# Gated cross-attention with a mixture of experts: three scores at the head of a step, then both max products, the jobs and the fourth score

### What does this kernel compute?

```python
def _L0_xattn_ref(x, y, Wq, bq, Wk, bk, Wv, bv, W1, b1, W2, b2):
    q = (x @ Wq + bq).reshape(B, N, NUM_HEADS, HEAD_DIM)
    k = (y @ Wk + bk).reshape(B, M, NUM_HEADS, HEAD_DIM)
    v = (y @ Wv + bv).reshape(B, M, NUM_HEADS, HEAD_DIM)
    scores = jnp.einsum('bnhd,bmhd->bhnm', q, k) * scale
    attn = jax.nn.softmax(scores, axis=-1)
    out = jnp.einsum('bhnm,bmhd->bnhd', attn, v).reshape(B, N, IMAGE_DIM)
    h = jax.nn.relu(out @ W1 + b1)
    return h @ W2 + b2
...
x = x + jnp.tanh(g_xattn[0]) * _L0_xattn_ref(_layernorm(x, axis=-1), ctx_768, ...)
x = x + jnp.tanh(g_ffn[0]) * _L0_ffn_ref(_layernorm(x, axis=-1), ...)   # shared expert and top 2 of 8
```

### What was edited?

The third score of a step, `st(4m + 1)`, moves from behind the jobs to the head of the step; both max products stand between it and the jobs (before, one ahead and one behind them), and the fourth score that the step issues, `st(4m + 2)`, alone behind the jobs. The ring, ScalarE's and VectorE's order follow: ScalarE takes three exponentials ahead of the job, VectorE both reductions.

```diff
     for u, mt, _, jobs in steps:
         m = MT * u + mt
-        ring += [("st", idx) for idx in (4 * m - 1, 4 * m) if idx >= 0] + jobs + [("st", 4 * m + 1), ("st", 4 * m + 2)]
+        ring += [("st", idx) for idx in range(max(4 * m - 1, 0), 4 * m + 2)] + jobs + [("st", 4 * m + 2)]
...
                 if at > 0:
                     exp(at - 1)
                 exp(at)
+                exp(at + 1)
                 for job in jobs:
                     take(job)
-                exp(at + 1)
                 exp(at + 2)
...
                 if at > 0:
                     st(at - 1)
                 st(at)
-                for pair in chunk[0:1]:
+                st(at + 1)
+                for pair in chunk:
                     score(pair)
                 for job in jobs:
                     do(job)
-                for pair in chunk[1:2]:
-                    score(pair)
-                st(at + 1)
                 st(at + 2)
                 if at > 0:
                     pv(MT * u + mt - 1)
...
-                for pair in chunk[0:1]:
+                for pair in chunk:
                     top_of(pair)
                 for job in jobs:
                     do(job)
-                for pair in chunk[1:2]:
-                    top_of(pair)
                 if hg == 3 and b > 0:
                     second_statistics(b - 1, mt)
```

### What does the profiler show before the change?

The page is one execution under the profiler, slowest core; times in us unless marked ns, Lnnn a source line. Parts: engine busy times, 40 slices in busy tenths (PEclk is TensorE's granted clock), DMA queues, the critical chain, the costliest instruction groups (busy, mean ns, idle before and its releaser), DMA issues. The chain is left out here.

```text
span 1199.6 us, 15465 instructions
## 1 busy us (share of the span) xinstructions
PE 1116.1 (93%) x5662; PEld 546.4 (46%) x5662; DVE 659.6 (55%) x895; ACT 570.6 (48%) x1056; POOL 136.5 (11%) x158
## 2 busy tenths in 40 slices
PE   5879999999999999999999999979969999999984
PEld 2533445444444444435444443435535555555552
DVE  4688776885776886676886783106212222222245
ACT  2117776775676776676776677512101111111110
POOL 4400000020000020000000030200720000000045
PEclk9759999999999999999999999868989999999997
DMA  9852404540404540404440401008611111111125
GB/s 318 116 94 27 55 2 59 101 60 8 53 2 59 101 56 5 60 1 59 60 48 14 59 6 54 5 4 283 234 61 32 40 44 44 45 38 42 36 69 151
DMA packets 51130, 78.10 MB, mean 65 GB/s; under 512 B 10993, under 2 KB 36210, under 8 KB 51058
## 3 DMA queue, kind: packets, MB, share of 16 engines
q1 hardware_dynamic: 45184, 66.87, 29.3%
q0 software_dynamic: 3072, 8.39, 2.2%
q10 hardware_dynamic: 2802, 1.85, 0.6%
HBM read 32.34 MB, written 16.52 MB: 41 GB/s over the span
## 5 line engine op out<-in xcount | busy, mean ns | idle before, releaser
L526 ACT ACTIVATE probs<-ring_ps 128x512 f32<-128x512 f32 (+1 forms) x832 | 443.3, 597 | 189.1 <-PE ring_ps L658 184.6
L762 DVE TENSOR_REDUCE mpart<-s_ps 128x2 f32<-128x1024 f32 x384 | 458.8, 1221 | 104.4 <-PE s_ps L645 103.8
L658 PE MATMUL ring_ps<-qst,kst 64*128 64x512 f32 (+1 forms) x832 | 230.1, 464 | 3.6 <-ACT probs L526 3.1
L673 PE MATMUL pv_ps<-probs,vp 128*32 128x512 f32 (+2 forms) x1664 | 224.6, 613 | 0.7 <-ACT probs L526 0.7
L645 PE MATMUL s_ps<-kst,qst 63*128 63x512 f32 (+1 forms) x1024 | 191.8, 418 | 11.5 <-DVE mpart L762 11.3
L658 PEld LDWEIGHTS ring_ps<-qst,kst 64*128 64x128 f32 (+1 forms) x832 | 96.7, 182 | 213.6 <-ACT probs L526 101.7
L968 ACT ACTIVATE s_sb<-gu_ps 128x512 f32<-128x512 f32 x55 | 32.9, 597 | 292.8 <-PE gu_ps L1043 292.8
L1043 PE MATMUL gu_ps<-wgu,xbT 128*128 x312 | 144.0, 604 | 7.0 <-issue 7.0
L1172 DVE TENSOR_TENSOR h_sb<-s_sb,gu_ps 128x512 f32<-128x512 f32 x55 | 37.7, 686 | 191.7 <-ACT s_sb L968 191.6
L645 PEld LDWEIGHTS s_ps<-kst,qst 63*128 63x128 f32 x1024 | 95.2, 194 | 84.9 <-DVE mpart L762 65.8
L1043 PEld LDWEIGHTS gu_ps<-wgu,xbT 128*128 128x128 f32 x312 | 56.3, 190 | 77.7 <-issue 77.6
(11 more groups left out here) (130 smaller groups left out, 747.4 us busy)
## 6 DMA issues: line engine op xcount, KB each, us to landing
kst<-parts SPq DMA_DIRECT2D x64, 200.5 KB, 4.3
kst<-parts SPq DMA_DIRECT2D x64, 100.2 KB, 4.2
sorted_x<-zeros SPq DMA_DIRECT2D x1, 4992.0 KB, 19.1
xb<-sorted_x SPq DMA_DIRECT2D x39, 128.0 KB, 2.2
sorted_y<-ysb SPq DMA_DIRECT2D x39, 128.0 KB, 1.7
qst<-parts SPq DMA_DIRECT2D x64, 64.0 KB, 4.2
wgu<-in_WgT SPq DMA_DIRECT2D x16, 256.0 KB, 8.0
wgu<-in_WuT SPq DMA_DIRECT2D x16, 256.0 KB, 8.2
```

Of the source, the lines that this page charges most:

```text
L526: nc.scalar.activation(probs[0:w, m % NPB, h, :], ring_ps[0:w, bank(("st", idx)), :], ACT.Exp, scale=SCALE).then_inc(exp_done, 1)
L658: nc.tensor.matmul(ring_ps[0:w, bank(("st", idx)), :], kst[u % NKB][rows, h // 2, mt * P:mt * P + w], qst[u % NKB][rows, h // 2, :], start ...
L673: last = nc.tensor.matmul(pv_ps[32 * h:32 * h + c1 - c0, :], values[:, c0:c1], probs[0:w, m % NPB, h, :], start=(mt == 0), stop=(mt == MT ...
L762: nc.vector.tensor_reduce(mpart[:, heads, t, q], s_ps[:, n % NSP], AX.X, ALU.max).then_inc(s_free, 1)
```

### How fast was the old version?

| | before |
|---|---|
| median of 3 runs | 1209.1 us (1208.05 to 1211.36) |
| profiled execution, its own time | 1201.4 us |
| its span | 1199.6 us |
| TensorE matmuls busy | 1116.1 us (93%) |
| VectorE busy | 659.6 us (55%) |
| ScalarE busy | 570.6 us (48%) |
| granted TensorE clock, mean | 0.956 |

### What did the forecast say?

Steps without a job hang on a ScalarE loop (2.60 us), job steps on the job's bank: +0.53 less 0.42, net +0.11 in 114 steps, 12.5 us. With 1 to 3 us unhidden, 1209 + 14 = 1223 us, range 1210 to 1237.

### Faster or slower?

Slower: a run takes 3.1% more time than it did.

| | before | after |
|---|---|---|
| median | 1209.1 us (10 runs, 1206.2 to 1212.7) | 1252.6 us (9 runs, 1234.0 to 1254.2) |
| ratio after to before | | 1.0311 (95%: 1.026 to 1.0363) |
| profiled execution, its own time | 1201.4 us | 1250.0 us |
| head of unit 0's third step | 88.1 us | 88.6 us |
| head of the last unit's second step | 739.5 us | 771.1 us |

A forecast was written before the change was run, and what follows sets the result against it.

The forecast's parts named there:

- The direction (slower): Whole kernel: slower than before, chance 0.74; within 0.3% 0.13, faster by over 0.3% 0.13.
- the wait for the bank: Steps with a job: the job can't start before about 1.19 us behind the head, 0.66 before; +0.53 us a step.
- the saving behind the job: Steps with a job: one lone score of about 0.24 us replaces two pairs of 0.33 each; -0.42 us a step.
- The steps without a job and those with a transposed maximum: Attention steps held by the fourth score's bank: no change, 2.60 us without a job; 15 transposes of the maxima.
- its 114 steps: Attention steps with a job other than a transposed maximum: about 114, net +0.11 us each, 12.5 us in all.
- VectorE's later job: VectorE takes the job behind two reductions of 2.36 us together; mostly hidden, 1 to 3 us added for the rest.
- The way to a faster kernel: Job steps: row halves pack closer and ScalarE frees the first bank sooner; 0.24 us in 114 steps gives 1182 us.

### Why was the prediction wrong: a lone score behind a job and the clock of the last unit?

The direction (slower) and the wait for the bank were right; the saving behind the job was mis-sized, and the clock of the last unit wasn't foreseen. Forecast were 1223 us with a range of 1210 to 1237; measured were 1252.6 us, 43.5 above the kernel before. In the traces 31.1 us of the loss lie ahead of the last unit and 17.9 in it.

In what follows a job is a product that all 128 rows of the array take part in (a projection, a sum, a division and the like), a score or half of a max product takes one half of the rows, and a pair is two of these in opposite halves. The head of a step is its first score.

**The main cause: the third score ahead of the job hands the job the bank of the head's first score.** With three banks and three scores in front, the job waits for the exponential of that score. In a step with a projection of the keys it starts 1.19 us behind the head (532.72 to 533.91), where it started 0.66 us behind the head before (510.69 to 511.35). Before, it had the bank of the score just ahead of the head, which had long been read; that is one score earlier, and not two as the prediction has it, which changes nothing in the sum. This part was forecast as +0.53 and measured as +0.53. Net of what is saved behind the jobs, this wait cost 28.9 us ahead of the last unit. With only the third score moved, max products and VectorE's order as before, the wait is the same (1.18) and the kernel took 1259.2 us, 52 more than before; with only the second max product moved ahead, the job started at 0.9 us without that wait and the kernel took 1215.6 us, 8.7 more.

**The steps without a job and those with a transposed maximum: right.** They were said to stay as they are. They take 2.60 us before and 2.61 after, and 3.09 us on both sides.

**The step that failed: what is saved behind the job.** Two pairs had stood behind the job and took 0.66 us; one lone score is left there, and the prediction priced it at 0.24 us, a saving of 0.42. Its 0.24 was 0.42 less the 0.18 of a weight load, as if that load could be hidden. Here it wasn't: behind the job the load of the score starts only with the job's end (535.45), and `pv` starts at 535.87, 0.42 us later. The saving is 0.24, and the net loss of a step 0.29 instead of 0.11. The trace has 103 such steps ahead of the last unit, and they lost 28.9 of the 31.1 us there. With 0.29 in place of 0.11 for its 114 steps the prediction's sum would have been about 1244 us, so this term is the larger part of the miss of 30 us. With the second max product still behind the job, one score more or less costs nothing at all (0.66 us with one score behind the pair, 0.66 with two): a score is cheap as half of a pair, and a lone one behind a full-array product was the dearest place seen here.
The Trainium skill, page "TensorEngine Tiling (Array Packing)", section "Key Properties", says that a change of the tiling mode drains TensorE, while different tiles can load and multiply in parallel. By that rule the load of the 64-row score stands in the open behind a 128-row job; the trace agrees (load at 535.45, `pv` at 535.87).

**The last unit: not foreseen.** The prediction counted its 11 jobs like the others. In the traces its last twelve steps took 60.1 us instead of 42.2, and most of that goes with the granted clock: a mean of 0.65 against 0.91, with 0.50 from 772 to 796 us and in later stretches again. At 1.00 a step with a transpose in the new order takes 3.2 us (3.1 before), at 0.50 it takes 5.1. With the change in all units but the last the kernel took 1234.6 us, 27.7 more than the one before beside it; with the change in the last unit alone it lost 11.7 us, and with the last unit changed only in its first five or its last eight steps 32.2 and 32.8. So about 12 to 16 of the 43.5 us come with the new order in the last unit, and neither half of it carries them alone.

How the order does this isn't shown. It doesn't start the first fall: the clock fell at 772 us, and the first step in which the two orders differ begins at 775. The order doesn't fix the cost either: with only the third score moved the last unit has the same order as in the whole change, and three of the four runs, at a mean clock of 0.956 to 0.963, were 48 to 55 us above the kernel before, of which the steps ahead of the last unit make up 51.7 in the trace of the fourth. Of nine runs of the changed kernel eight took 1250 to 1254 us at a mean clock of 0.941 to 0.946, and one 1234.0 us at 0.961. What decides when the clock falls and returns stays open.
The Trainium skill, page "TensorE: Matmul & The Clock Gate", section "The HAM clock gate (the "warmup" mystery)", says that recent activity of TensorE moves its clock between 1.2 and 2.4 GHz and that the moment of the change differs from run to run. The two levels of the rows (0.50 and 1.00) agree with it; the spread of the nine runs fits it, but no trace of the faster one shows where its clock fell.

**VectorE's later job: small, as said.** 1 to 3 us had been added for it. In the whole change it shows in nine steps just behind a transposed maximum, where the job starts 1.46 to 1.49 us behind the head because the head's second score waits for VectorE: about 2.5 us in all. With only the second max product and its reduction moved ahead, the division and maximum steps lost 10.9 us (a division step 3.82 instead of 3.41, ended by VectorE's division), as there the head's first score takes the job's bank. In the whole change it is the second score; a division step takes 3.69, 0.28 more, just as a sum step does, so this wait is nearly hidden behind that for the bank.

**The way to a faster kernel didn't show.** It was that seven half-array products in a row pack closer and that ScalarE, fed three scores at once, frees the first bank sooner. In most steps the job is released by ScalarE and not by the products' end, and ScalarE frees the bank 1.18 to 1.19 us behind the head, as before.

### What carries over to other kernels?

Where several kinds of work rotate through a small ring of banks, moving one user ahead of another changes whose data the second one waits for: count back as many places as there are banks (three here) in the new order before costing anything else. Cost a move of a half-array product by its neighbours: one half of a pair was nearly free here, alone behind a full-array product it cost its load and its stream. And look at the stretches in which TensorE is already partly idle on their own, because the clock can fall there, and a change of a few tenths of a microsecond in a step then came with 12 to 16 us.

### What did the runs show of the hardware that had not been expected?

- A 64-row score of 512 columns took 0.42 us to the next instruction when it stood alone behind a 128-row product, and 0.32 us behind a pair of half-array products, as much as a whole pair took (0.33 to 0.34).
- The granted clock fell to 0.50 at 772 us, in a stretch in which TensorE had been idle for about 0.45 us in each step of 2.55 us, and in one kernel it stayed there for 24 us while the records show TensorE busy for 5.3 to 5.7 of each 6 us. In another kernel, with the same steps up to there, it stayed at 1.00 for 18 us more.
- With the clock at 0.50 a step with a transpose took 5.1 us and at 1.00 3.2 us.
